# Mixture layers: shared expert in 512-token blocks, logits in column groups, one-hot pairs four at once, results added two tiles at a time

**Trace summary.** How to read it: one execution, slowest core, us unless ns; L and a number is a source line. 1 busy time by engine, 2 the same in 40 slices (tenths; PEclk the granted TensorE clock), 3 DMA queues, 4 the chain that set the end, 5 groups by cost and what they waited for, 6 DMA issues and landing times. The chain is left out here.

```text
span 3330.3 us, 55596 instructions
## 1 busy us (share of the span) xinstructions
PE 2633.7 (79%) x17810; PEld 1952.2 (59%) x17810; DVE 1543.0 (46%) x3347; ACT 1092.3 (33%) x2183; POOL 658.6 (20%) x721
## 2 busy tenths in 40 slices
PE   5886799458754479999856899989999998679983
PEld 4665555335532246666533788867887887456652
DVE  5663422335556646666545456533333433452224
ACT  3442133024434445555325222213222222113330
POOL 1110055035520022222141000000000000016640
PEclk8885799757875689999978999989999999789996
DMA  5001022100001000000010200000000000402233
GB/s 169 0 0 49 7 75 84 38 34 0 0 16 60 0 29 5 4 4 5 5 65 0 84 6 6 5 29 1 0 0 0 0 0 0 144 18 88 84 93 99
DMA packets 39066, 109.02 MB, mean 33 GB/s; under 512 B 8082, under 2 KB 22290, under 8 KB 35946
## 3 DMA queue, kind: packets, MB, share of 16 engines
q1 hardware_dynamic: 26658, 73.94, 6.6%
q0 software_dynamic: 12288, 33.57, 3.3%
HBM read 84.42 MB, written 23.07 MB: 32 GB/s over the span
## 5 line engine op out<-in xcount | busy, mean ns | idle before, releaser
L1086 PE MATMUL banks<-h_features,arena 128*128 (+1 forms) x3072 | 353.6, 277 | 3.1 <-PEq L121 3.1
L1086 PEld LDWEIGHTS banks<-h_features,arena 128*128 128x128 f32 x3072 | 347.6, 193 | 5.9 <-issue 3.8
L1076 PE MATMUL banks<-arena 128*128 128x512 f32 x640 | 287.2, 598 | 7.0 <-PEq L121 7.0
L1150 PE MATMUL banks<-arena,work_L_xattn 128*128 128x256 f32 x1024 | 242.0, 392 | 3.8 <-PEq L1148 3.8
L1150 PEld LDWEIGHTS banks<-arena,work_L_xattn 128*128 128x128 f32 x1024 | 195.7, 196 | 35.0 <-issue 9.4
L1687 DVE TENSOR_TENSOR arena<-arena,banks 128x176 f32<-128x176 f32 x192 | 64.9, 338 | 323.2 <-DVEq L1686 323.2
L1605 PE MATMUL banks<-arena 88*128 (+1 forms) x768 | 208.5, 395 | 4.5 <-PEq L1603 4.5
L1076 PEld LDWEIGHTS banks<-arena 128*128 128x128 f32 x640 | 116.5, 190 | 154.3 <-issue 153.0
L956 ACT ACTIVATE work_L_self<-banks 128x512 f32<-128x512 f32 x192 | 114.6, 597 | 274.5 <-ACTq L157 274.5
L1593 PE MATMUL banks<-arena 128*128 x512 | 188.2, 491 | 11.3 <-DVE arena L1805 5.0
L919 POOL TENSOR_TENSOR inverse_deviation<-variance,minus_half 128x1 f32<-128x1 f32 x48 | 25.9, 540 | 841.5 <-POOLq L918 841.5
(11 more groups left out here) (308 smaller groups left out, 5027.8 us busy)
## 6 DMA issues: line engine op xcount, KB each, us to landing
work_L_ffn<-parts_L_ffn SPq DMA_DIRECT2D x16, 512.0 KB, 3.3
arena<-in_L_ffn_at_gu SPq DMA_DIRECT2D x1, 6336.0 KB
arena<-in_L_ffn_at_gu SPq DMA_DIRECT2D x4, 1408.0 KB
rows_L_ffn<-h_tokens SPq DMA_DIRECT2D x2, 2048.0 KB, 8.5
work_L_ffn<-parts_L_ffn SPq DMA_DIRECT2D x16, 256.0 KB, 2.6
arena<-in_L_ffn_at_w SPq DMA_DIRECT2D x4, 1024.0 KB
arena<-in_L_xattn_at_wq SPq DMA_DIRECT2D x2, 2048.0 KB
arena<-in_L_xattn_at_wo SPq DMA_DIRECT2D x2, 2048.0 KB
```

The lines of the kernel that those rows point to most:

```text
L1076: ins = pe.matmul(out, lhs[k], rhs[k][:, c * BANK:(c + 1) * BANK], start=(k == 0), stop=(k == len(lhs) - 1))
L1086: ins = pe.matmul(out[:, t * P:t * P + P], weights(4 * c + t, k), G["hT"][:, k, bass.ds(i * P, P)], start=(k == 0), stop=(k == KT - 1))
L1150: ins = pe.matmul(y_bank[:, 0:DIM], s["oT"][:, t, :], w["wo"][:, t, :], start=(t == 0), stop=(t == FT - 1))
```

**Old kernel.**

| | us |
|---|---|
| median of 3 runs (lowest to highest) | 3342.45 (3328.6 to 3345.04) |
| profiled execution | 3332.26 |
| its span | 3330.3 |
| PE busy | 2633.7 (79%) |
| PEld busy | 1952.2 (59%) |
| DVE busy | 1543.0 (46%) |
| ACT busy | 1092.3 (33%) |
| POOL busy | 658.6 (20%) |

**Task.**

```python
x2 = rmsnorm(hid, ln2_w).reshape(-1, h)
logits = x2 @ gate_w.T
probs = jax.nn.softmax(logits, axis=-1)
top_w, top_i = jax.lax.top_k(probs, TOPK)
top_w = top_w / jnp.sum(top_w, axis=-1, keepdims=True)
wfull = jnp.sum(jax.nn.one_hot(top_i, E, dtype=x2.dtype) * top_w[..., None], axis=1)
gu = jnp.einsum('th,eih->tei', x2, w1)
g, u = (gu[..., :I], gu[..., I:])
act = jax.nn.silu(g) * u
down = jnp.einsum('tei,ehi->teh', act, w2)
routed = jnp.einsum('te,teh->th', wfull, down)
sgu = x2 @ sh_gu_w.T
sg, su = (sgu[..., :SHI], sgu[..., SHI:])
shared = jax.nn.silu(sg) * su @ sh_down_w.T
return hid + (routed + shared).reshape(b, s, h)
```

**Change tried.** The shared expert holds 128 of its inner features (352, padded to 384, so three chunks) stationary and streams 512 tokens, so that its gates come out as features and need no turning; three of the four blocks are interleaved with the routing and one comes behind the slots. The logits are computed with the router stationary in four column groups of TensorE, one for each block of 512 tokens, copied and turned. The one-hot rows and columns are made for four tiles by one instruction each. The weights of the choices are computed behind the slots list. Scattered results are added to two tiles in turn, with one link for both. The shared weights, the router and the constants of the last mixture are loaded one layer earlier.

Left out are the buffer sizes and the host's layout of the weights: the shared weights are padded with zeros to three chunks of 128, the router with zeros to 32 columns.

```diff
...
@@ -1444,13 +1450,16 @@
     nc, sem = C.nc, C.sem
     pb = G["psum"]
     xt_bank, g_bank, t_bank, y_bank = pb[0:2], pb[2:4], pb[4:6], pb[6:8]
-    logits_bank, rank_bank, slot_bank = pb[0], pb[1], pb[0]
+    big_g, big_u, big_y = pb[0:2], pb[2:4], pb[4:6]
+    flat_bank, logits_bank, rank_bank, slot_bank = pb[6], pb[7], pb[6], pb[7]
     final = L["tail"] == "final"
     K, NT, E, HALF = L["topk"], L["slots"], EXPERTS, INTER // 2
-    FRONT = 8 if K == 2 else 9
+    BLOCKS = TOKENS // BLOCK
+    FRONT = (BLOCKS - 1) * SCH
+    SETS, PER = K * TILES // 4, 2 if K == 2 else 3
     TRASH = K * TOKENS
     tri, iota = w["consts"][:, 0:P], w["consts"][:, P:2 * P]
-    token, fresh = w["consts"][:, 2 * P:2 * P + TILES], w["consts"][:, 2 * P + TILES:2 * P + TILES + E]
+    token = w["consts"][:, 2 * P:2 * P + TILES]
     rows_out, y_out = G["rows"][L["name"]], G["ys"][L["name"]]
     ident = G["ident"]
     C.open_block()
@@ -1538,27 +1547,24 @@
             act.sem_inc(sem(f"y_free{j % 2}"), 1)
             act.sem_inc(sem("y_ready"), 1)
 
-        def shared(units, exps=None):
-            silu(0)
-            if exps:
-                exps()
-            for u in range(units):
-                turned(u % 2)
-                if u + 1 < units:
-                    silu((u + 1) % 2)
-
-        def router_exp():
-            act.wait_ge(sem("router_exp_go"), 1).then_inc(sem("router_exp_go"), -1)
-            act.activation(s["lg"], s["lg"], ACT.Exp).then_inc(sem("router_exp_done"), 1)
-
-        shared(2 * FRONT, router_exp)
+        def shared(u):
+            act.wait_ge(sem("gate_full"), 1).then_inc(sem("gate_full"), -1)
+            act.activation(s["big_silu"][:, u % 2, :], big_g[u % 2], ACT.Silu).then_inc(sem("silu_ready"), 1)
+
+        act.wait_ge(sem("flat_full"), 1).then_inc(sem("flat_full"), -1)
+        act.activation(s["lgT"], flat_bank, ACT.Copy).then_inc(sem("flat_ready"), 1)
+        act.wait_ge(sem("router_exp_go"), 1).then_inc(sem("router_exp_go"), -1)
+        act.activation(s["lg"], s["lg"], ACT.Exp).then_inc(sem("router_exp_done"), 1)
+        for u in range(FRONT):
+            shared(u)
         silu(0)
         for j in range(NT):
             turned(j % 2)
             if j + 1 < NT:
                 silu((j + 1) % 2)
             y(j)
-        shared(2 * (TILES - FRONT))
+        for u in range(SCH):
+            shared(u)
         if not final:
             turn_all_scalar(act, G, pb[0:2])
 
@@ -1570,11 +1576,14 @@
                     pe.wait_ge(sem(name), 16 * len(pairs))
 
         def logits():
-            arrived("router_in")
-            for t in range(TILES):
-                for k in range(KT):
-                    ins = pe.matmul(logits_bank[:, t * E:(t + 1) * E], G["hT"][:, k, t * P:t * P + P], w["router"][:, k, :],
-                                    start=(k == 0), stop=(k == KT - 1))
+            for k in range(KT):
+                for b in range(BLOCKS):
+                    ins = pe.matmul(flat_bank[32 * b:32 * b + 32, :], w["router"][:, k, :], G["hT"][:, k, b * BLOCK:(b + 1) * BLOCK],
+                                    start=(k == 0), stop=(k == KT - 1), tile_position=(0, 32 * b), skip_group_check=True)
+            ins.then_inc(sem("flat_full"), 1)
+            pe.wait_ge(sem("flat_ready"), 1).then_inc(sem("flat_ready"), -1)
+            for i in range(4):
+                ins = pe.transpose(logits_bank[:, i * P:i * P + P], s["lgT"][:, i * P:i * P + P], ident)
             ins.then_inc(sem("logits_full"), 1)
 
         def ranks():
@@ -1605,40 +1614,46 @@
                 ins = pe.matmul(out, s["aT"][0:HALF, b, q, :], weights(q), start=start and q == 0, stop=stop and q == 1)
             return ins
 
-        def shared_gates(t0, u):
-            t, a = t0 + u // 2, u % 2
-            gates(a, lambda k: G["hT"][:, k, t * P:t * P + P], lambda k: w["gu"][:, E + a, k, :])
-
-        def shared_rest(t0, u, units):
-            t, a = t0 + u // 2, u % 2
-            turn(a)
-            if u + 1 < units:
-                shared_gates(t0, u + 1)
-            if a == 0:
-                pe.wait_ge(sem(f"y_free{t % 2}"), 1).then_inc(sem(f"y_free{t % 2}"), -1)
-            ins = down(a, y_bank[t % 2][:, 0:DIM], lambda q: w["down"][0:HALF, E + a, q, :], a == 0, a == 1)
-            if a == 1:
+        def shared_gates(b0, u):
+            b, c = b0 + u // SCH, u % SCH
+            for out, q in ((big_u, 1), (big_g, 0)):
+                for k in range(KT):
+                    ins = pe.matmul(out[u % 2], w["shared"][:, q, k, c * P:c * P + P], G["hT"][:, k, b * BLOCK:(b + 1) * BLOCK],
+                                    start=(k == 0), stop=(k == KT - 1))
+            ins.then_inc(sem("gate_full"), 1)
+
+        def shared_down(u):
+            c = u % SCH
+            pe.wait_ge(sem("big_act_ready"), 1).then_inc(sem("big_act_ready"), -1)
+            if c == 0:
+                pe.wait_ge(sem("y_used"), 1).then_inc(sem("y_used"), -1)
+            for t in range(4):
+                ins = pe.matmul(big_y[t // 2][:, (t % 2) * DIM:(t % 2 + 1) * DIM], s["big_act"][:, u % 2, t * P:t * P + P],
+                                w["shared_down"][:, c, :], start=c == 0 and t % 2 == 0, stop=c == SCH - 1, skip_group_check=True)
+            if c == SCH - 1:
                 ins.then_inc(sem("shared_full"), 1)
 
         def place(n):
 
+            pe.wait_ge(sem("hot_ready"), 1).then_inc(sem("hot_ready"), -1)
             for m in range(4):
-                pe.wait_ge(sem("hot_ready"), 1).then_inc(sem("hot_ready"), -1)
-                i = 4 * n + m
-                pe.matmul(slot_bank[:, 0:NT], s["hot_row"][:, i % 8, :], s["hot_col"][:, i % 8, :], start=(i == 0),
-                          stop=(i == K * TILES - 1)).then_inc(sem("hot_used"), 1)
-            if i == K * TILES - 1:
-                pe.sem_inc(sem("slots_full"), 1)
+                ins = pe.matmul(slot_bank[:, 0:NT], s["hot_row"][:, n % 2, m, :], s["hot_col"][:, n % 2, m, :],
+                                start=(n == 0 and m == 0), stop=(n == SETS - 1 and m == 3))
+            ins.then_inc(sem("hot_used"), 1)
 
         logits()
-        arrived("chunk_in0")
         shared_gates(0, 0)
+        shared_gates(0, 1)
         ranks()
-        for u in range(2 * FRONT):
-            shared_rest(0, u, 2 * FRONT)
-            if 0 <= u - 2 < 4 * K:
-                place(u - 2)
-        for c in range(1, 5):
+        for u in range(FRONT):
+            shared_down(u)
+            if u + 2 < FRONT:
+                shared_gates(0, u + 2)
+            for n in range(PER * (u - 1), min(PER * u, SETS)):
+                if n >= 0:
+                    place(n)
+        pe.wait_ge(sem("y_used"), 1)
+        for c in range(4):
             arrived(f"chunk_in{c}")
         pe.wait_ge(sem("experts_ready"), 1).then_inc(sem("experts_ready"), -1)
         expert = {}
@@ -1668,10 +1683,12 @@
             pe.wait_ge(sem(f"y_free{j % 2}"), 1).then_inc(sem(f"y_free{j % 2}"), -1)
             down(j % 2, y_bank[j % 2][:, 0:DIM], lambda q: w["down"][0:HALF, bass.ds(expert[j], 1), q, :], True, True)\
                 .then_inc(sem("y_full"), 1)
-        REST = 2 * (TILES - FRONT)
-        shared_gates(FRONT, 0)
-        for u in range(REST):
-            shared_rest(FRONT, u, REST)
+        shared_gates(BLOCKS - 1, 0)
+        shared_gates(BLOCKS - 1, 1)
+        for u in range(SCH):
+            shared_down(u)
+            if u + 2 < SCH:
+                shared_gates(BLOCKS - 1, u + 2)
         if not final:
             turn_all_tensor(pe, G, pb[0:2])
 
@@ -1687,19 +1704,28 @@
             e.tensor_tensor(s["act"][:, b, :], s["silu"][:, b, :], g_bank[b][:, INTER:2 * INTER], ALU.mult)\
              .then_inc(sem("act_ready"), 1)
 
-        def shared_y(t):
+        def shared_product(u):
+            e.wait_ge(sem("silu_ready"), 1).then_inc(sem("silu_ready"), -1)
+            e.tensor_tensor(s["big_act"][:, u % 2, :], s["big_silu"][:, u % 2, :], big_u[u % 2], ALU.mult)\
+             .then_inc(sem("big_act_ready"), 1)
+
+        def shared_y(b):
             e.wait_ge(sem("shared_full"), 1).then_inc(sem("shared_full"), -1)
-            x = G["x"][:, t, :]
-            link(e.scalar_tensor_tensor(out=x, in0=y_bank[t % 2][:, 0:DIM], scalar=gate, in1=x, op0=ALU.mult, op1=ALU.add))
-            e.sem_inc(sem(f"y_free{t % 2}"), 1)
+            for t in range(4):
+                x = G["x"][:, 4 * b + t, :]
+                ins = e.scalar_tensor_tensor(out=x, in0=big_y[t // 2][:, (t % 2) * DIM:(t % 2 + 1) * DIM], scalar=gate, in1=x,
+                                             op0=ALU.mult, op1=ALU.add)
+            link(ins)
+            e.sem_inc(sem("y_used"), 1)
 
         def pick():
 
             e.wait_ge(sem("router_cleared"), 1).then_inc(sem("router_cleared"), -1)
             e.wait_ge(sem("logits_full"), 1).then_inc(sem("logits_full"), -1)
-            lg = logits_bank[:, 0:TILES * E].rearrange("p (t e) -> p t e", t=TILES)
```

(155 more changed lines are left out.)

**Outcome.** Faster: a run takes 4.5% less time than it did.

The changed kernel took 3189.01 us (median of 4 runs, 3177.72 to 3192.06). Its ratio to the kernel before is 0.9554, 95% interval 0.9528 to 0.958. The kernel before, timed four times beside it, took 3337.14 us (median, 3328.6 to 3345.04), so the ratio means 149 us less, where 137 were forecast; the forecast time of 3205 us was 16 us too long. The profiled execution took 3186.73 us, its span was 3184.9 us, 145.4 less than before.

The account below looks back on a forecast made before the run. The prediction took both mixtures to be bound by chains between TensorE and VectorE, not by one engine. Savings of 20 + 10 + 46 + 10 + 5 + 54 = 145 us, trimmed to 137, gave 3205 us, range 3172 to 3245.

Parts of the forecast that it names:

- The tails: Last scatter to statistics or last addition: 96 us each, forecast 42 in the first mixture, 50 in the last; 54 and 46 saved.
- the landing of the last scatter: Start of each mixture's tail: six microseconds allowed before the additions.
- The logits: Front of each mixture: sixteen column-group passes in about 4 us; 20 us saved in the last mixture, 10 in the first.
- the one-hot builds of the last mixture: Last mixture's front: builds 45 us, 70 us to the first routed gates, 10 us less; 5 us less in the first mixture.
- the six terms: Savings, last and first mixture: logits 20 and 10, one-hot stretch 10 and 5, tails 46 and 54; sum 145 us.
- The 8 us taken off for stretches at the low clock: Whole kernel: the summed saving of 145 us was trimmed to 137 us for low-clock stretches.

**Why the prediction was right in direction and size, and where a step failed.**

**The main cause.** The changed kernel is 145 us shorter in its span, and 113 us of that are the tails behind the routed slots: 96.1 us became 31.7 in the first mixture, 96.8 became 48.1 in the last. Before, the shared expert ran tile by tile in two small units, and every second unit needed a product of VectorE that stood in its queue behind the additions of two tiles. TensorE waited 36.6 us in twelve pieces in the first mixture's tail and 37.8 us in nine in the last one's. After the long waits it ran at the low level of its clock (granted 0.50 behind the first one), where four 352-column passes took 2.56 us for 1.35. With the weights stationary and 512 tokens streamed there are three units instead of sixteen or fourteen, no turning, and two units are ahead of VectorE. TensorE now waits 0.7 and 4.8 us, and the first mixture's tail is set by VectorE's additions, the last one's by them and by the reloads of scattered results.

**It is the blocks, not the paired additions.** With the additions alone paired in the old kernel it took 3325.88 us, 13 us less than the old kernel by its ratio, and the tails were still 85.0 and 95.0 us. With the pairing alone undone in the changed kernel the tails were 35.6 and 53.6 us, only 9.4 us more together.

**It is not that fewer tokens were left.** With two blocks behind the slots instead of one, 8 tiles as in the old kernel's first mixture, that tail took 38.1 us, and the whole kernel 3157.98 us, 33 us less than the changed kernel. For the same 8 tiles TensorE was busy 29.7 us in this tail and 50.5 us in that of the old kernel. So the placement of three blocks in front even costs time: with one block moved behind (and, in the last mixture, four one-hot sets with a unit instead of three), the two fronts took 29.9 us less and the two tails 7.3 us more, because TensorE's extra work in the tail is hidden behind the additions, and in front it is not.

**What is not shown.** A block differs from the small units in three ways: it costs TensorE less work, it has fewer hand-overs to VectorE, and TensorE runs two units ahead. No run separates these; small units with their product queued ahead of the additions, say, were not tried. Nor were the column groups of the logits, the early loads or the later weights of the choices run alone; what is said of the logits below is read from the traces of the two kernels.

**The tails, step by step.** The forecast took VectorE's additions for the bound of the tail, added 6 us for the landing of the last scatter and about 5 us for stalls on reloads, and came to 42 us in the first mixture and 50 in the last. The bound was right. The last mixture's 48.1 was close: a pair took 3.96 us for the 4.2 forecast, and VectorE stood idle 5.2 us in all before the last five. The first mixture's 31.7 was 10 us under the forecast. The landing was as allowed, the first pair began 5.9 us after the last scatter. But from there to the statistics 25.8 us passed, where the forecast had 31 us of work and the 5 us of stalls: the work was 5 us less, and no reload held VectorE up (it was idle 0.5 us at most before any later pair).

**The logits.** The forecast of 4 us for sixteen passes in column groups held. They took 3.40 us in the first mixture at a granted clock of 0.54, and 3.64 us in the last at 0.50. Sixteen full-width passes of 512 columns took 7.03 us at 1.00, which would be 14.1 us at 0.50 (an estimate by the clock): 3.9 times as long. The Trainium skill says in "TensorE: Matmul & The Clock Gate", section "Why this matters for your kernels", that outputs 32 wide in different column groups run concurrently, and gives 2.38 times for three of them. This trace agrees that they run side by side, with 3.9 times for four; no run here has three. With the early constants the last mixture reached its first one-hot build 31.3 us after its start instead of 55.9, a gain of 24.6 us where 20 were forecast. In the first mixture the same part took 28.5 us instead of 45.5, a gain of 17.0 where 10 were forecast. From the start of the logits to VectorE's first read of them it took 5.1 us instead of 13.7, and VectorE's wait for the exponential fell from 4.98 to 0.68 us; the other 4 us were not taken apart.

**The step that failed: the one-hot builds of the last mixture.** The forecast said 70 us from the first build to the first routed gates, 10 less than before. It measured 84.6 us, 5 more than before. The 45 us forecast for the builds were 60.5; what follows them took 24 us for the 25 forecast. The forecast had priced TensorE's work for a unit at the full clock (8.4 us) and taken the sets as ready. But three sets go with a unit and there were two buffers, so the third was begun only after TensorE had used the first: VectorE waited 22.3 us for buffers and TensorE 7.6 us for sets, at a granted clock of 0.83. With a third buffer and nothing else changed the builds took 45.6 us at a granted clock of 0.93, the whole stretch 69.5 us, both the forecast's figures, and the kernel 3166.74 us, 23 us less than with two. In the first mixture, where two sets go with a unit, the stretch from first build to first routed gates took 56.0 us instead of 67.0, 11 less where 5 were forecast. Sets of four are themselves a gain: put alone into the old kernel they cut the last mixture's stretch from 79.7 to 70.4 us.

**What cancelled.** The slots of the last mixture (from its first to its last scatter) took 252.6 us instead of 241.8, where the forecast had no change. Waits of TensorE for gathered rows in that stretch (us in total, times, longest), the kernel before, the changed kernel, and the one with three one-hot buffers:

```profile
PE banks L1650 <- DMA arena<-rows_L_ffn,work_L_ffn: 6.5, 12, 2.2
```

```profile
PE banks L1665 <- DMA arena<-rows_L_ffn,work_L_ffn: 17.6, 17, 1.8
```

```profile
PE banks L1665 <- DMA arena<-rows_L_ffn,work_L_ffn: 8.6, 18, 2.0
```

So the 10.8 us are mostly longer waits for gathers. The stretch took 241.0 to 241.8 us in the profiled executions of the old kernel and of both its variants, 248.8 to 252.6 in the changed kernel and two of its variants, but 240.9 with the third one-hot buffer. The routed code is the same in all. What makes the gathers come late was not settled. This loss, 7 us of front in the last mixture and 4.5 us outside both mixtures stand against a first mixture that gained 20 us more than forecast and a last tail that gained 3 more. That the six terms added to 145 us and the span fell by 145.4 is luck: they cancelled. The 8 us taken off for stretches at the low clock made the forecast worse, not better.

**What to carry to other kernels.**

Where two engines are each busy for half of a stretch, look at what stands in the queue ahead of the operation that the other one waits for: here a product behind additions cost TensorE 36.6 us of waiting in a tail of 96.1 us, and larger units that run two ahead took it away. When one unit of work takes several buffered sets, count the buffers against the sets of a unit and not against the producer's speed. And work that fits beside a stretch bound by another engine is cheaper there than in front, even if it lengthens that engine's list: moving one block of the shared expert from each front to each tail took 29.9 us off the fronts, part of it perhaps by regrouping the one-hot sets, and put 7.3 us on the tails.

**What the runs showed of the hardware.**

Four 32-column matmuls in different column groups ran at practically four times the rate of one after the other (3.64 us for sixteen passes at a granted clock of 0.50, by 7.03 us for sixteen full-width passes at 1.00). One comparison of 128 x 512 elements with both inputs broadcast took 0.68 us on VectorE, as long as a plain product of that size (0.67 to 0.69 us), and replaces four single ones at 0.29 us with a link behind each. The same 208 matmuls of the one-hot builds took 51.33 us where TensorE waited for sets in between, at a granted clock of 0.83, and 43.61 us without most of these waits, at 0.93.
